# Reordering the start of the expert loop: batch 3's ranks and exponentials ahead of tile 0's transposition and cast, tile 4's transposition behind the second half of tile 3's gate_up

**Profile.** The page is one execution under the profiler, slowest core; times in us unless marked ns, Lnnn a source line. Parts: engine busy times, 40 slices in busy tenths (PEclk is TensorE's granted clock), DMA queues, the critical chain, the costliest instruction groups (busy, mean ns, idle before and its releaser), DMA issues.

```text
span 883.7 us, 16747 instructions
## 1 busy us (share of the span) xinstructions
PE 768.7 (87%) x3566; PEld 624.4 (71%) x3567; DVE 595.4 (67%) x1068; ACT 402.9 (46%) x663; POOL 311.6 (35%) x352
## 2 busy tenths in 40 slices
PE   4444737569899999999999999999999999999993
PEld 2224436457788888788888878878788878888882
DVE  4687889777757557668575766766776576775541
ACT  3998898522425225524253342543452254352221
POOL 1330667746323223233232323323233223232231
PEclk9685655559999999999999999999999999999997
DMA  8501141255654624565555747566646354823331
GB/s 284 204 1 48 48 46 52 66 181 161 167 133 105 177 49 131 166 189 134 151 117 158 183 99 219 118 182 200 186 122 187 71 162 91 225 52 61 56 60 31
DMA packets 70706, 112.06 MB, mean 127 GB/s; under 512 B 29894, under 2 KB 32198, under 8 KB 70598
## 3 DMA queue, kind: packets, MB, share of 16 engines
q1 hardware_dynamic: 32454, 74.22, 25.5%
q0 software_dynamic: 18416, 36.53, 21.5%
q10 hardware_dynamic: 19728, 0.15, 1.2%
HBM read 84.05 MB, written 28.90 MB: 128 GB/s over the span
## 4 chain that ended last, share of the span: by engine, by line
PE 68%; issue 3%; DVE 2%; POOL 1%; ACT 1%; ACTq 1%; DVEq 1%; DMA 0%; POOLq 0%
PE gate_up_ps L852 40%; PE bank L852 22%; PE bank L842 3%; PE bank L834 3%; POOL slot_rows L393 1%; ACT w L655 1%; DVE hl L1037 1%; DVE w L1074 0%; DMA xg<-xn_rows,gslot 0%; DVE gu L1043 0%; ACTq L609 0%; DVEq L254 0%; DVEq L1069 0%; ACTq L254 0%; POOL out_dram L437 0%
## 5 line engine op out<-in xcount | busy, mean ns | idle before, releaser
L852 PE MATMUL gate_up_ps<-w,xh 128*128 (+1 forms) x1152 | 365.0, 398 | 0.3 <-DVE xl L1032 0.3
L852 PEld LDWEIGHTS gate_up_ps<-w,xh 128*128 128x128 f32 x1152 | 212.9, 190 | 41.4 <-issue 0.5
L437 POOL DMA_INDIRECT out_dram<-yb,aslot x72 | 132.2, 1836 | 289.7 <-ACT yb L636 255.1
L852 PE MATMUL gate_up_ps<-w,xl 128*128 (+1 forms) x576 | 227.1, 394 | 0.0
L852 PE MATMUL bank<-w,hh 128*128 (+1 forms) x576 | 180.5, 395 | 7.8 <-DVE hl L1037 6.8
L629 ACT ACTIVATE sg<-gc 128x512 f32<-128x512 f32 x72 | 45.6, 634 | 221.6 <-DVE gc L1047 221.6
L1043 DVE TENSOR_TENSOR gu<-gate_up_ps,bgu 128x1024 f32<-128x1024 f32 x72 | 88.1, 1224 | 70.5 <-PE gate_up_ps L852 70.3
L428 POOL DMA_INDIRECT xg<-xn_rows,gslot x75 | 75.6, 1007 | 169.0 <-DMA gslot<-slot_rows 152.9
L852 PEld LDWEIGHTS bank<-w,hh 128*128 128x128 f32 x576 | 107.8, 189 | 36.5 <-issue 14.6
L1037 DVE TENSOR_TENSOR hl<-bank,hh 128x512 fp32r<-128x512 f32 x72 | 49.5, 688 | 117.2 <-ACT hh L623 117.2
L852 PEld LDWEIGHTS gate_up_ps<-w,xl 128*128 128x128 f32 x576 | 109.1, 189 | 23.6
(11 more groups left out here) (209 smaller groups left out, 792.8 us busy)
## 6 DMA issues: line engine op xcount, KB each, us to landing
raw_w<-_L_ffn_gate_up_proj_dram SPq DMA_DIRECT2D x64, 512.0 KB, 4.3
raw_w<-in_L_ffn_down_proj_dram SPq DMA_DIRECT2D x64, 256.0 KB, 5.6
bgu<-n_gate_up_proj_bias_dram SPq DMA_DIRECT2D x16, 512.0 KB, 6.9
x_sb<-in_x_dram SPq DMA_DIRECT2D x4, 1024.0 KB, 11.8
xn_rows<-xn SPq DMA_DIRECT2D x4, 1024.0 KB, 6.3
out_dram<-x_sb SPq DMA_DIRECT2D x4, 1024.0 KB, 6.5
xg<-xn_rows,gslot POOLq DMA_INDIRECT x75, 4.1
out_dram<-yb,aslot POOLq DMA_INDIRECT x72, 4.8
```

The lines of the kernel that those rows point to most:

```text
L437: pool.indirect_dma_start(out_v, bass.IndirectOffsetOnAxis(aslot[:, k, 0:1], 0), yb[:, k % 2, :], None, bounds_check=TOKENS - 1, oob_is_er ...
L852: last = nc.tensor.matmul(out_ps, lhs[:, rows], w[:, bass.ds(buf, 1), part, c, cols].rearrange("p a d -> p (a d)"), start=(m == 0), stop=( ...
```

**Old kernel.**

| | before |
|---|---|
| time, median of 3 runs | 890.1 us (887.18 to 891.48) |
| profiled execution: time, span | 885.58 us, 883.7 us |
| busy over the span: TensorE, VectorE, ScalarE, GpSimd | 87%, 67%, 46%, 35% |
| TensorE busy from 246 to 872 us | 617.27 of 626 us, granted clock 1.00 |
| TensorE busy from 218 to 229 us | 8.90 of 11 us, granted clock 1.00 |
| granted clock from 188 to 197, 197 to 202, 202 to 229 us | 0.50, 0.78, 1.00 |
| granted clock from 229 to 234.1, 234.1 to 246 us | 0.67, 1.00 |

**Task.**

```python
# block 1, per batch
sim = einsum('bhnd,bhmd->bnm', Q, K) / (sqrt(d) * H)
mask = sim >= 153rd_largest_of_each_row(sim)
A = sigmoid(sim) * mask
x = x + (1 - g) * layernorm(x) + g * (A + A.T) / 2
# block 2, over all 2048 tokens, xn = layernorm(x)
logits = xn @ router_weight.T + router_bias
top_val, top_idx = top_k(logits, 4);  scores = softmax(top_val)
gate_up = einsum('th,ehd->etd', xn, gate_up_proj) + bias      # 16 experts, 512 -> 1024
gate, up = min(gate_up[..., ::2], 7), clip(gate_up[..., 1::2], -7, 7)
h = (up + 1) * gate * sigmoid(1.702 * gate)
x = x + sum_over_experts(scores * (h @ down_proj + down_bias))
```

**Change tried.** Four things are moved; no operation is added or removed. ScalarE's exponentials of batch 3 stand ahead of `high_x(0)`, and TensorE's ranks of batch 3 ahead of `tr_x(0)`. VectorE's `low_x(0)` stands behind the writing of batch 3's payload. In step 3 alone, TensorE's `tr_x(4)` stands behind the second half of gate_up of tile 3 (and ahead of `down(2)`), ScalarE's `high_x(4)` behind `sigmoid(3)`, `scale_y(2)` and `split_first(1)`, and VectorE's `low_x(4)` behind `gate(3)` and `split_first(1)`.

```diff
 ScalarE, step(T, k):
-                high_x(T + 1, (k + 1) % UNROLL)
+                if not known(T, FROZEN) or T < FROZEN - 1:
+                    high_x(T + 1, (k + 1) % UNROLL)
                 if not known(T, FROZEN):
                     split_high(own, "early")
                 sigmoid(T, k)
...
                     split_high(own, "late")
                 elif T >= FROZEN - 2:
                     split_first(T - (FROZEN - 2))
+                if known(T, FROZEN) and T == FROZEN - 1:
+                    high_x(T + 1, (k + 1) % UNROLL)
...
+            exponentials(EARLY)
             high_x(0, 0)
-            exponentials(EARLY)
             routed(EARLY)
 TensorE, step(T, k):
-                tr_x(T + 1, (k + 1) % UNROLL)
+                if not known(T, FROZEN) or T < FROZEN - 1:
+                    tr_x(T + 1, (k + 1) % UNROLL)
                 if known(T):
                     bias_rows(EARLY)
                 if known(T, 2) and T == 1:
                     pe.wait_ge(S["bo_done"], NT)
                 gate_up(T, k, 1, buf)
+                if known(T, FROZEN) and T == FROZEN - 1:
+                    tr_x(T + 1, (k + 1) % UNROLL)
                 if not known(T):
                     down(T - 1, (k - 1) % UNROLL, field(pe, own, "buffer_before"))
 
+            rank(EARLY)
             tr_x(0, 0)
-            rank(EARLY)
 VectorE, step(T, k):
-                low_x(T + 1, (k + 1) % UNROLL)
+                if not known(T, FROZEN) or T < FROZEN - 1:
+                    low_x(T + 1, (k + 1) % UNROLL)
                 gate(T, k, field(dve, own, "bias"))
                 if not known(T, FROZEN):
                     split_low(own)
                 elif T >= FROZEN - 2:
                     split_first(T - (FROZEN - 2))
+                if known(T, FROZEN) and T == FROZEN - 1:
+                    low_x(T + 1, (k + 1) % UNROLL)
 VectorE, batch b:
                 ins.then_inc(S["hot_done"], 1)
-                if b == EARLY:
-                    low_x(0, 0)
                 dve.wait_ge(S["ex_done"], 2 * b + 2)
...
                 V.tensor_copy(payload[:, sl, 1].bitcast(fp32), ...).then_inc(S["payload_done"], 1)
+                if b == EARLY:
+                    low_x(0, 0)
```

**Predicted.** From tile 4 on TensorE sets the time, so the start of tile 4's gate_up counts: 2.4 us later, plus at least 1.6 for the clock and 0.5 for the longer gap, +4.5 us; predicted 894.6 us, range 890.8 to 897.8.

**Effect.** The edit hardly moved the run time (+0.32%).

| | before | after |
|---|---|---|
| time, median of 39 runs each | 890.5 us (885.1 to 898.43) | 892.74 us (888.61 to 901.11) |
| ratio | | 1.0032, 95% interval 1.0017 to 1.0047 |
| profiled execution: time, span | 885.58, 883.7 us | 890.96, 889.1 us |
| end of batch 3's one-hot sums (last of four additions, line 1181 before, 1190 after) | 189.40 us | 190.61 us |
| step 5's gate_up begins | 246.47 us | 252.16 us |

The change costs 0.32%, 2.85 us of 890.5, with the interval at 1.5 to 4.2 us; it is slower beyond the noise, but by less than the 4.45 us from which a kernel counts as slower here. The single profiled executions differ by more: 5.4 us in span, 1.2 of it already there when the one-hot sums end, 4.5 in the stretch that the change acts on, and nothing lost behind step 5.

The account below looks back on a forecast made before the run.

Parts of the forecast that it names:

- the total: Whole kernel: +4.5 us, predicted 894.6 us, range 890.8 to 897.8; faster 0.06, same 0.42, slower 0.52.
- The slowdown and its mechanism: Start of step 4: tile 4's low part ends at 239.3, 2.4 us after 236.88; 6.3 us idle, clock cost 1.6 plus 0.5.
- the prediction's rival: Tile 4's step: clock holds, freed of weights' split it wins back small waits, leaving 1 to 2 us; same 0.42.
- The step on the first half: Batch 3's payload comes some 4 us earlier, and so scatters and tile 4's gather, which the second part alone makes uncritical.
- The step that the second half alone makes the gather uncritical: TensorE, step 3: gate_up's second half fills the wait from 227.1 to 229.8 us; tile 4's gather had landed by then.
- the old wait: TensorE ahead of tile 4's transposition, before: 2.0 us idle, then matmuls in 4.35 us where full clock takes 2.74.

**Why the prediction was right in the total and wrong in its parts.**

The main cause of the slowdown is the place of tile 4's cast and low part behind the split of expert 1's weights. The cast waits for ScalarE's scaling of tile 2, which waits for down(2), the last work of step 3, and then for two casts of weights; the low part waits for two subtractions on VectorE (3.43 us). TensorE, which had its gap in front of the transposition filled, stands idle for 6.50 us between down(2) and step 4, and makes the next 12 matmuls in 4.70 us instead of 2.72, at a granted clock of 0.63 between 241.1 and 246 us. With the split alone moved behind the cast and the low part the changed kernel took 887.72 us instead of 892.74 (ratios to the kernel before 0.9958 and 1.0032, so 6.6 us less), the wait fell to 2.28 us, and the stretch from batch 3's one-hot sums to step 5 from 61.55 to 55.26 us.

Point by point:

- **The slowdown and its mechanism were right.** The prediction said +4.5 us: step 4 begins 2.4 us later, because the cast and the low part of tile 4 behind the scaling of tile 2 and the weights' split give TensorE a gap of 6.3 us (measured 6.50), and the clock falls behind it, at a cost of some 2.1 us (measured 4.70 less 2.72, 2.0). The measured change over 39 runs is 2.85 us (1.5 to 4.2), below the 4.45 us from which a kernel counts as slower here, though the prediction held "slower" to be the likeliest (0.52). The first trace of before and the trace after differ by 4.5 us in the stretch: step 4 begins 3.0 us later against the one-hot sums, 2.0 us go to the clock, and 0.5 us are won back in step 4, as the prediction's rival had it for tile 4's small waits. That the clock's part comes from the idle time is shown too: with 22 matmuls added in the gap, the 12 matmuls took 3.02 us and the kernel 888.3 us, ratio 0.9989 (0.9964 to 1.0013).
- **The step on the first half failed.** The prediction gave no value to bringing the payload (what the scatters of batch 3 write) forward by 4 us, because in the first trace the gather of tile 4's rows had landed by the time the reordered TensorE would ask for it. With the first half alone, the ranks and exponentials ahead of tile 0, the kernel took 885.16 us, by the ratio 4.9 us less than before (0.9945, 0.9918 to 0.9971).
- **The step that the second half alone makes the gather uncritical failed.** With the second half alone, the order of step 3, the kernel took 897.61 us (ratio 1.0077, 1.0052 to 1.0102), 6.9 us more than before and not 4.5. In its trace, that of the slowest of its ten runs, TensorE waited 4.45 us for the gather even behind gate_up's second half, and 6.50 us again for the low part.
- **That the total came near is in part luck.** The two errors had opposite signs: a first half put at nothing that gave 4.9 us, and a second half put at 4.5 us that took 6.9. The measured 0.32% is close to what the halves give together, 0.77 less 0.55, 0.22%. And the 4.5 us between the traces stand against the very execution from which the prediction was read: against the second one (next point) the stretch after is 2.1 us shorter (61.55 and 63.67 us).
- **Both errors have one root: a single execution was read as the kernel.** The profiled execution of before took 885.58 us, 4.9 below the median. There tile 4's gather landed at 229.09 us, just ahead of the issue of expert 2's weight load at 229.37, and took 3.23 us. In a second execution of the same program (893.14 us, 2.6 above the median) it was issued 2.3 us later against the one-hot sums, took 6.65 us, and TensorE waited 7.73 us for it instead of 2.2 (2.0 as the prediction read it); the stretch to step 5 was 63.67 us instead of 57.07. So the prediction priced the old wait by a favourable case. The median lies between the two executions, and two traces do not tell what the wait usually costs.
- **What the first half buys is a margin.** The gather was issued 36.5 to 39.3 us behind the one-hot sums in the four traces with the late payload (the kernel before twice, the second half alone, TensorE's order alone), and 34.2 to 36.7 in the four with the early one. It took 3.2 to 3.4 us in the five traces where it landed ahead of the issue of expert 2's weight load, and 5.65, 6.51 and 6.65 us in the three where that load was issued 0.9 to 1.5 us behind the gather's own issue. Two things run beside the late gathers. One is the load. The Trainium skill, "DMA: Bandwidth & Descriptors", section "Issuing engines are not separate DMA queues", says that transfers started by different engines run on the same DMA engines and interleave; these eight durations agree with it. The other is VectorE, whose subtractions of expert 1's weights release that load when they end: all three late gathers began while they ran, and their instruction on GpSimd took 1.77 to 2.27 us instead of 0.98, ending 0.85 us behind the subtraction each time. That is 0.8 to 1.3 of the 2.3 to 3.4 us. The rest fits the load. No run held back either, so this division is read from the traces and not shown by taking one away.
- **The payload's 4 us do not reach the gather in full, and what makes it late is open.** With the first half alone the last scatter was issued 4.7 us earlier than before, against the same end of the one-hot sums, and the gather 0.65 us earlier. Between them stand the scatters' landing, which SyncE still waited 6.5 us for, and the load of the slots. The 1 MB store of batch 3's rows of x (x_sb) is a likely reason: in all eight traces the slots' load went out 1.2 to 2.3 us after that store had landed, and the store took 12.1 to 15.0 us in the three traces with the late gather and 7.7 to 9.7 us in the other five. No run moved it.
- **TensorE's order alone was neither.** With only TensorE's transposition moved, the time did not change (ratio 0.9991, 0.9963 to 1.0019): step 4 then followed down(2) without a wait, with 12 matmuls in 2.77 us, but TensorE waited 4.84 us for the late gather first.

The Trainium skill, "TensorE: Matmul & The Clock Gate", section "What's actually happening", says that the throttled state is the default and that activity releases it; the 4.70 us behind 6.50 us of idleness, against 3.02 with the gap filled, agree.

**What to carry to other kernels.**

When work on one engine is moved later, look at what now stands ahead of its consumers on the other engines: here TensorE's new order alone left the time where it was, while the cast put behind unrelated weight work opened a gap of 6.50 us. A wait for a DMA that ends just ahead of another transfer's issue is not a fixed cost; look at a second execution, above all when the profiled one lies below the median, before a term is taken from it. Two halves of a change that touch the same wait should be priced apart: here one alone gave 4.9 us and the other alone took 6.9.

**What the runs showed of the hardware.**

The clock's answer to a short gap was not the same each time. Behind 2.2 us of waiting (kernel before, first trace) 12 matmuls took 4.35 us at a granted clock of 0.61, behind 1.80 us (first half alone) 2.75 us at 1.00, and behind 2.28 us (split moved back) 3.03 us at 1.00. Behind 4.45 us and more they took 4.6 to 5.0 us in all five such gaps, at 0.53 to 0.62. So of three gaps of about 2 us, two cost their own length and at most 0.3 us more, and the third cost 1.6 us more.

A gather's instruction on GpSimd that began during one of VectorE's subtractions of weights (128x1536, 1.75 us each) ended just behind it. In the eight traces 35 gather instructions began while such a subtraction ran; 34 of them ended 0.85 to 0.88 us after it, whether 0.06 or 1.6 us of it had passed; the longest took 2.58 us. The median of the gather instructions begun elsewhere was 1.00 us. No run moved the subtractions out of the gather's way.
